# Extra matrix columns in place of a removal turn, and GpSimd rows scaled by a broadcast tensor_tensor

**Trace summary.** One profiled execution on the slowest core, in us unless ns is written; L12 is line 12 of the kernel. 1 busy time (PEld: TensorE's weight loads), 2 busy tenths in 40 slices (PEclk: granted clock), 3 DMA queues, 4 the chain that ended last, 5 costly groups with the idle time before them and its releaser, 6 DMA issues.

```text
span 468.3 us, 9032 instructions; the slowest of 8 cores (456.6 to 468.3 us)
## 1 busy us (share of the span) xinstructions
PE 417.0 (89%) x2396; PEld 323.2 (69%) x2396; DVE 324.3 (69%) x1421; ACT 276.8 (59%) x987; POOL 191.7 (41%) x601
## 2 busy tenths in 40 slices
PE   1899999999999799979989999999989998998994
PEld 1688777677677565858756666676767785957983
DVE  4777899878888742695768757865875666534555
ACT  2755676766666623455677647765545553367674
POOL 0256767766676600454555645654550000000110
PEclk9998999989999955785999969987999999999998
DMA  7980000000000000000000000000000000000001
GB/s 172 281 228 7 2 2 2 1 2 2 1 2 1 2 1 1 0 2 2 1 2 0 4 1 2 0 3 1 2 1 1 2 0 1 2 0 0 2 1 45
DMA packets 6914, 9.17 MB, mean 20 GB/s; under 512 B 672, under 2 KB 3664, under 8 KB 6864
## 3 DMA queue, kind: packets, MB, share of 16 engines
q1 hardware_dynamic: 6626, 8.44, 6.4%
q10 hardware_dynamic: 238, 0.16, 0.5%
HBM read 8.02 MB, written 0.52 MB: 18 GB/s over the span
## 4 chain that ended last, share of the span: by engine, by line
PE 49%; POOL 13%; DVE 11%; ACT 10%; issue 8%; SPq 7%; DMA 0%; POOLq 0%; DVEq 0%; ACTq 0%
PE bank L1170 5%; PE bank L552 4%; SPq L417 3%; PE bank L542 3%; POOL reflectors L1775 3%; PE bank L1178 2%; PE bank L694 2%; PE bank L704 2%; SPq L420 2%; PE bank L715 2%; PE bank L532 2%; PE bank L963 2%; POOL h_rows_sb L1757 2%; POOL hv L1765 2%; PE bank L695 2%
## 5 line engine op out<-in xcount | busy, mean ns | idle before, releaser
L694 PEld LDWEIGHTS bank<-hv,reflectors 1*128 1x128 f32 x122 | 18.9, 194 | 34.1 <-issue 17.1
L1839 POOL COPY hid_t<-feat_t 128x128 f32<-128x128 f32 (+1 forms) x10 | 4.3, 463 | 91.6 <-DVE feat_t L2474 91.6
L1775 POOL TENSOR_SCALAR reflectors<-h_rows_sb,hv 1x127 f32<-1x127 f32 (+31 forms) x64 | 35.3, 551 | 6.0
L542 PE MATMUL bank<-at,w_t 128*128 128x512 f32 x64 | 37.3, 668 | 0.0
L1757 POOL TENSOR_SCALAR h_rows_sb<-h_rows_sb,hv 1x126 f32<-1x126 f32 (+60 forms) x61 | 33.0, 541 | 2.7 <-DVE h_rows_sb L2151 0.2
L704 PE MATMUL bank<-u_t,pair 128*128 128x127 f32 (+62 forms) x126 | 28.1, 307 | 6.0 <-ACT u_t L1470 6.0
L1751 POOL TENSOR_TENSOR hv<-reflectors,hv 1x1 f32<-1x1 f32 x62 | 11.5, 186 | 50.6 <-DVE hv L2147 45.1
L704 PEld LDWEIGHTS bank<-u_t,pair 128*128 128x128 f32 x126 | 22.1, 212 | 12.0 <-ACT pair L1463 8.5
L1685 ACT ACTIVATE hid_t<-bank,gate_b 128x128 f32<-128x128 f32 (+3 forms) x72 | 26.2, 423 | 6.9 <-PE bank L1178 4.0
L715 PE MATMUL bank<-h_rows_sb 1*128 1x127 f32 (+61 forms) x124 | 28.0, 307 | 1.8 <-DVE h_rows_sb L2120 1.6
L694 PE MATMUL bank<-hv,reflectors 1*128 1x1 f32 x122 | 24.2, 265 | 4.0 <-DVE reflectors L2113 4.0
(11 more groups left out here) (432 smaller groups left out, 1290.4 us busy)
## 6 DMA issues: line engine op xcount, KB each, us to landing
con<-in_constants SPq DMA_DIRECT2D x1, 579.5 KB, 4.3
out<-x SPq DMA_DIRECT2D x2, 256.0 KB, 2.3
w_nat<-in_L_gnn_W SPq DMA_DIRECT2D x2, 128.0 KB, 7.4
e_int<-in_L_gnn_src ACTq DMA_DIRECT2D x1, 128.0 KB
l_w<-in_L_gnn_W SPq DMA_DIRECT2D x2, 64.0 KB
wg<-in_L_gnn_Wg SPq DMA_DIRECT2D x2, 64.0 KB
adj_n<-in_adj SPq DMA_DIRECT2D x1, 64.0 KB, 4.7
x<-in_x SPq DMA_DIRECT2D x4, 0.5 KB, 10.9
```

Of the source, the lines that this page charges most:

```text
L542: mm(l0_mid[k][:, :], w_t[:, WB_W1 + k, :], at[n % 2][:, :, :], start=True, stop=True).then_inc(s["l0_hid"], 1)
L694: mm(h_ct, raw(h), before(h, FACTOR), start=True, stop=False)
L1775: pool.tensor_scalar(reflectors[:, h % 4, 1, k:P], pv(h)[:, k:P], scalar(h, LIVE), None, ALU.mult)\
```

**Old kernel.**

| what | value |
|---|---|
| time, median of 3 runs | 475.01 us (471.89 to 477.37) |
| the profiled execution, span of its slowest core | 468.3 us |
| PE / DVE / ACT / POOL busy | 417.0 / 324.3 / 276.8 / 191.7 us |
| POOL scaling the row for `h_p` (L1757), mean of one | 541 ns x61 |
| POOL scaling the kept row (L1775), mean of one | 551 ns x64 |
| POOL tensor_scalar of one element (L1740), mean of one | 259 ns x62 |
| mean granted TensorE clock, core 0 | 0.921 |

**Computes.**

```python
def _L1_gnn_ref(features, A, W1, b1, W2, b2):
    deg = jnp.sum(A, axis=0) + jnp.sum(A, axis=1) - jnp.diagonal(A)
    d_inv_sqrt = jnp.where(deg > 0, jax.lax.rsqrt(deg), 0.0)
    L = jnp.diag(deg) - A
    L_norm = d_inv_sqrt[:, None] * L * d_inv_sqrt[None, :]
    _, U = jnp.linalg.eigh(L_norm)
    agg = jnp.einsum('mn,bnd->bmd', U.T, features)
    h = jax.nn.relu(agg @ W1 + b1)
    out = h @ W2 + b2
    return jnp.einsum('nm,bmd->bnd', U, out)

x = _layernorm(x + _L0_gnn_ref(x, adj, ...))   # batch norm over all 64 graphs
x = _layernorm(x + _L1_gnn_ref(x, adj, ...))   # eigenvectors
x = _layernorm(x + _L2_gnn_ref(x, ...))        # edge attention
x = _layernorm(x + _L3_gnn_ref(x, adj, ...))   # graph convolutions, LSTMs
```

**Modification.** The removal turn, its solve and the second product of `pe_col` are gone; every turn holds four steps, also the polished ones. In steps 0 to 32 the matrix has 34 more columns, which carry the part of the isolated nodes through the same reflectors; at step 32 one product with these columns takes the shift out. The small constant that the second product of `pe_col` added is now a bias of the ScalarE copy. `pool_scaled` and `pool_kept` scale their rows by tensor_tensor with a broadcast scalar. The pieces of the first layer stand in the same places of the turns, and now in the ninth turn too, with one aggregation behind the second rows and one behind the third; the filler products of `kept_busy` are not called any more.

```diff
-STEPS_BEFORE = 32
+SHIFT_UNTIL = 32
+TRACKED = SHIFT_UNTIL + 2
...
 def steps_of(turn):
-    if turn < STEPS_BEFORE // 4:
-        return list(range(4 * turn, 4 * turn + 4)) + [None]
-    if turn == STEPS_BEFORE // 4:
-        return [STEPS_BEFORE] + [None] * 4
-    first = STEPS_BEFORE + 1 + sum(5 if t in POLISHED else 4 for t in range(STEPS_BEFORE // 4 + 1, turn))
-    fifth = first + 4 if turn in POLISHED and first + 4 < HALF else None
-    return [first + n for n in range(4)] + [fifth]
+    return range(4 * turn, 4 * turn + 4)
...
+def tracked_until(step):
+    return P + TRACKED if step <= SHIFT_UNTIL else P
...
             def pe_col(h):
-                mm(h_ct, raw(h), before(h, FACTOR), start=True, stop=False)
-                mm(h_ct, con[0:1, C_TINY + P - 1 - k:C_TINY + 2 * P - 1 - k], ones[0:1, 0:1], start=False, stop=True).then_inc(s["h_ct"], 1)
+                mm(h_ct, raw(h), before(h, FACTOR), start=True, stop=True).then_inc(s["h_ct"], 1)
...
             def pe_rows(h):
-                mm(bank[5][:, k:P], pair[:, h:h + 2 * P - 1:2], a_sb[:, k:P], start=True, stop=True).then_inc(s["h_rows"], 1)
-                if h != STEPS_BEFORE - 1:
-                    mm(h_mat[:, k:P], ident, a_sb[:, k:P], start=True, stop=False)
+                n = tracked_until(h)
+                mm(bank[5][:, k:n], pair[:, h:h + 2 * P - 1:2], a_sb[:, k:n], start=True, stop=True).then_inc(s["h_rows"], 1)
+
+            def pe_matrix_again(h):
+                k, n = h + 1, tracked_until(h + 1)
+                mm(h_mat[:, k:n], ident, a_sb[:, k:n], start=True, stop=False)
+
+            def pe_shifted(h):
+                if h < SHIFT_UNTIL:
+                    pe.wait_ge(s["h_z"], h + 1)
+                    mm(h_mat[:, P:P + TRACKED], raw(h), z_step(h), start=False, stop=False)
+                if h == SHIFT_UNTIL:
+                    pe.wait_ge(s["basis_turned_sb"], 1)
+                    pe_matrix_again(h)
+                    mm(h_mat[:, h + 1:P], z_t[:, :], z_scaled[:, h + 1:P], start=False, stop=False)
...
+            def pe_shifted_turned(h):
+                if h != SHIFT_UNTIL:
+                    return
+                pe.wait_ge(s["h_z"], h + 1)
+                mm(h_zt, a_sb[:, P:P + TRACKED], ident, start=True, stop=False)
+                mm(h_zt, z_step(h), raw(h), start=False, stop=True).then_inc(s["basis_pe"], 1)
...
             def jacobi_turn(i):
...
                 pe_rows(h1)
-                behind_second_rows(i)
+                pe_again(h1)
+                aggregate(a_tile(i, 0))
+                hidden(a_before(i, 1), 1)
+                out(b_tile(i - 1, 1), 1)
+                out(b_tile(i - 1, 2), 0)
                 pe_col(step_after(h1))
+                pe_shifted(h1)
                 pe_rank(h1)
...
                 if i in POLISHED:
-                    pe_rows(h4)
                     kept_warm(i + 1, E)
                     pe_v(i)
                     weights_beside(i, 1)
-                    pe_col(step_after(h4))
-                    pe_rank(h4)
...
-            def removal_turn(i):
...
             def act_column(h):
                     act.wait_ge(s["h_ct"], h + 1)
-                    f(c_col(h), h_ct, ACT.Copy, scale=con[:, C_FROM + h:C_FROM + h + 1]).then_inc(s["h_col"], 1)
+                    f(c_col(h), h_ct, ACT.Identity, scale=con[:, C_FROM + h:C_FROM + h + 1],
+                      bias=con[:, C_FAINT + h:C_FAINT + h + 1]).then_inc(s["h_col"], 1)
...
             def act_copied(h):
+                if h == SHIFT_UNTIL:
+                    act.wait_ge(s["basis_pe"], AT_SHIFTED)
+                    f(z_t[:, :], h_zt, ACT.Copy)
+                    f(z_scaled[:, :], h_zt, ACT.Copy, scale=-SHIFT).then_inc(s["basis_turned_sb"], 1)
                 act.wait_ge(s["h_rank"], h + 1)
-                f(a_sb[:, h + 2:P], h_mat[:, h + 2:P], ACT.Copy).then_inc(s["h_copied"], 1)
+                n = tracked_until(h + 1)
+                f(a_sb[:, h + 2:n], h_mat[:, h + 2:n], ACT.Copy).then_inc(s["h_copied"], 1)
...
             def pool_scaled(h):
-                    pool.tensor_scalar(p_row(h)[:, k:P], pv(h)[:, k:P], before(h, SIGMA), None, ALU.mult).then_inc(s["h_p"], 1)
+                    pool.tensor_tensor(p_row(h)[:, k:P], pv(h)[:, k:P], before(h, SIGMA).broadcast_to([1, P - k]), ALU.mult)\
+                        .then_inc(s["h_p"], 1)
...
             def pool_kept(h):
-                pool.tensor_scalar(reflectors[:, h % 4, 1, k:P], pv(h)[:, k:P], scalar(h, LIVE), None, ALU.mult)\
+                pool.tensor_tensor(reflectors[:, h % 4, 1, k:P], pv(h)[:, k:P], scalar(h, LIVE).broadcast_to([1, P - k]), ALU.mult)\
                     .then_inc(s["h_pv_kept"], 1)
...
+            def pool_z(h):
+                if h > SHIFT_UNTIL:
+                    return
+                pool.wait_ge(s["h_a_row"], h + 1)
+                if h > 1:
+                    pool.wait_ge(s["h_rank"], h - 1)
+                pool.tensor_scalar(z_step(h), a_row(h)[:, P:P + TRACKED], scalar(h, INVERSES + 1), -1.0, ALU.mult, ALU.mult)\
+                    .then_inc(s["h_z"], 1)
```

More of the change, by code:

```diff
@@ L46 @@
 FAINT = 1e-9
-REMOVAL = STEPS_BEFORE // 4
-A_FIRST, B_FIRST, C_AT = 1, REMOVAL + 1, SWEEPS - 1
-A_PER, B_PER = TILES // REMOVAL, 3
+A_TURNS = 8
+A_FIRST, B_FIRST, C_AT = 1, A_TURNS + 1, SWEEPS - 1
+A_PER, B_PER = TILES // A_TURNS, 3
 FIN_BASE = 3 * OWN_T
@@ L99, in steps_of @@
 def steps_of(turn):
-    if turn < STEPS_BEFORE // 4:
-        return list(range(4 * turn, 4 * turn + 4)) + [None]
-    if turn == STEPS_BEFORE // 4:
-        return [STEPS_BEFORE] + [None] * 4
-    first = STEPS_BEFORE + 1 + sum(5 if t in POLISHED else 4 for t in range(STEPS_BEFORE // 4 + 1, turn))
-    fifth = first + 4 if turn in POLISHED and first + 4 < HALF else None
-    return [first + n for n in range(4)] + [fifth]
-FRESH = (0, STEPS_BEFORE)
+    return range(4 * turn, 4 * turn + 4)
 def step_after(step):
-    return None if step is None or step in (STEPS_BEFORE - 1, HALF - 1) else step + 1
+    return None if step == HALF - 1 else step + 1
+def tracked_until(step):
+    return P + TRACKED if step <= SHIFT_UNTIL else P
 def a_tile(turn, k):
-    return A_PER * (turn - A_FIRST) + k if A_FIRST <= turn <= REMOVAL else None
+    return A_PER * (turn - A_FIRST) + k if A_FIRST <= turn <= A_TURNS else None
 def a_before(turn, k):
-    return a_tile(turn - 1, k) if turn <= REMOVAL else None
+    return a_tile(turn - 1, k)
 def b_tile(turn, k):
@@ L565, in l0_turned, with aggregate, hidden, out @@
                 t.then_inc(s["l0_turned"], 1)
[L567 to L579, removed]
+            def aggregate(n):
                 if n is not None:
                     l0_aggregate(n)
[L582 to L593, removed]
-                if n is not None:
[L595 to L606, removed]
-                if n is not None:
[L608 to L612, removed]
+            def hidden(n, k):
+                if n is not None:
+                    l0_hidden(n, k)
+            def out(n, k):
+                if n is not None:
+                    l0_out(n, k)
             def kept_busy(i):
-                if i >= B_FIRST:
-                    if i == B_FIRST:
-                        pe.wait_ge(s["l0_hid_sb"], 2 * TILES)
+                if i > B_FIRST:
                     mm(bank[7][:, 0:E], ident, con[:, 0:E], start=True, stop=True)
@@ new lines, in pe_kept_turned, with pe_kept_products @@
+            def pe_kept_turned():
+                for slot in range(4):
+                    pe.wait_ge(s[f"h_kept{slot}"], 16 * HALF // 4)
+                tr(k_big[:, 0:HALF], kept[0:HALF, 0, :], con[0:HALF, 0:HALF])
+                tr(k_big[:, HALF:P], kept[0:HALF, 1, :], con[0:HALF, 0:HALF]).then_inc(s["basis_pe"], 1)
+            def pe_kept_products():
+                pe.wait_ge(s["basis_turned_sb"], 2)
+                mm(k_n, wy_t[:, HALF:P], wy_t[:, 0:HALF], start=True, stop=True)
+                mm(k_nt, wy_t[:, 0:HALF], wy_t[:, HALF:P], start=True, stop=True).then_inc(s["basis_pe"], 1)
@@ L805, in first_turn @@
                 pe_col(h1)
+                pe_shifted(h0)
                 pe_rank(h0)
@@ L826, in first_turn @@
                 pe_y(0)
+                pe_v1(0)
                 pe_rows(h3)
+                pe_again(h3)
                 kept_fast(2, 2)
@@ L835, in jacobi_turn @@
             def jacobi_turn(i):
-                h0, h1, h2, h3, h4 = steps_of(i)
-                if i != B_FIRST:
-                    pe_rows(h0)
-                else:
-                    kept_fast(4, 2)
+                h0, h1, h2, h3 = steps_of(i)
+                pe_rows(h0)
+                pe_again(h0)
                 turn_ended(i - 1)
-                in_front_of_w(i)
+                hidden(a_before(i, 1), 0)
+                out(b_tile(i - 1, 1), 0)
                 pe_w(i)
+                pe_shifted_turned(h0)
                 pe_col(step_after(h0))
+                pe_shifted(h0)
                 pe_rank(h0)
```

(187 more changed lines are left out.)

328 lines of the change are left out of this document (76 added, 252 removed).

**Predicted.** The kernel was taken as a chain of sixteen eigenvector turns, the first eight 92% PE-busy, with a serial solve in the removal turn. Terms -13, -7, -9, -6 and +10 us sum to -25 us: 450 us, range 436 to 463.

**Effect.** New time over old: 0.9413, so faster.

The kernel takes 450.91 us (median of 4 runs, 444.22 to 453.35) against 475.17 us before (471.89 to 477.37). The ratio is 0.9413, with a 95% interval of 0.9314 to 0.9511: about 28 us less. The ratios of this document leave out executions in which one die ran at a lower clock than the other, the medians do not, and so the two differ by some us (two of these four executions, the profiled one among them, were such).

What follows compares the result with a forecast made beforehand.

Steps and rivals of the forecast that it cites:

- The removal turn becomes a turn like the others: Turn between the first eight and last seven, read as a serial solve: 32.9 to about 19.5 us, so -13 us.
- The fifth steps: Three of the last turns lose a fifth step, about -2.5 us each, -7 us together.
- The cheaper step: Every step: -9 us for the column's second product on PE and -6 us for the GpSimd row scaling, -15 us.
- the column's second product: On PE ahead of the next rows, lost in every step: -0.15 us net over 63 steps, -9 us.
- the GpSimd rows: Row scaling by tensor_tensor, 551 ns to an estimated 400; about a third of 0.3 us saved per step shows: -6 us.
- The new columns: 34 more columns for 33 steps, with thin product, longer copies and GpSimd row: about 0.4 us a step, +10 us.
- A time of about 482 us: Other side: added PE and GpSimd work on the path (26 us), lower clock from ninth turn (+10); slower by over 1%: 0.03.

**Why the prediction was right.**

The time came out at 450.9 us where 450 us was forecast. The main cause of the gain is that the removal turn and the three fifth steps are gone. The two step edits alone (a column by one product and a bias, and the cheaper GpSimd rows), put on the kernel before, gave a ratio of 0.9775. The even schedule with the same step edits and without the new columns gave 0.9330: the schedule is worth 4.5%, 21 us. The mean over the eight cores from the start of turn 2 to that of turn 15 tells the same order: 267.7 us before, 260.4 with the step edits, 241.3 with the even schedule too, 245.6 with the columns as well. The ninth turn alone went from 33.1 to 16.9 us, and to 20.3 us with the columns. The even schedule also moves pieces of the first layer into the ninth turn and drops the filler products of `kept_busy`; no run takes these apart from the solve.

- The removal turn becomes a turn like the others, forecast at -13 us (32.9 to 19.5). It measured 33.1 to 20.3 us, but 3.4 of the 20.3 are the new columns', which the forecast booked elsewhere; without them it was 16.2 us less. I had read its 32.9 us as a serial solve; nearly 10 us of it were the clock. It ran at 0.50 on five of eight cores, after TensorE had idled 2.49 us, and in 23.5 us on two cores at 1.00. With filler products in that gap, and nothing else changed, all eight cores took 22.6 to 23.8 us in it, and the kernel's ratio was 0.9848. So the size came out near, and the cause was incomplete: of the schedule's 21 us about 7 are clock, and the other 14 are the solve's chain and the fifth steps. The 7 are less than the 10, since four cores lost the clock again in later turns.
- The fifth steps, forecast at -7 us: the three turns went from 70.5 to 64.8 us, -5.7 us, the clock's part included.
- The cheaper step, forecast at -15 us (-9 for the column's second product, -6 for the GpSimd rows): a ratio of 0.9775 with both alone, -11 us. In turns 2 to 7 the split was wrong. With the single product alone they took 107.1 us, against 107.3 before; with the cheaper rows as well 103.3. There GpSimd was on the path ahead of TensorE, and work taken from TensorE could not show, while the rows gave 3.8 us in 24 steps, 0.16 us a step, where 0.1 was forecast. For the whole kernel the split stays open: the single product alone gave a ratio of 0.9793 (0.9666 to 0.9919), about 10 us, none of it in turns 2 to 7, and no run has the rows alone.
- The new columns, forecast at +10 us: mis-sized. Leaving them out moves the ratio from 0.9413 to 0.9330, 4 us, though these two intervals overlap, and the mean of turns 2 to 14 by 4.3 us. Turns 2 to 7 rose by only 0.3 us each, because the rows made cheaper on GpSimd made room for the new one. The larger part of the cost, 3.4 us, sits in turn 8 (16.9 to 20.3 us), which waits for the product that takes the shift out and where the clock dipped on five cores.
- The sum of the last two items was forecast at -5 us and came to about -7: the two errors went opposite ways and nearly cancelled. To that extent the closeness of 450 is luck.
- A time of about 482 us was given for the case that all the added work lands on the path (26 us) and the turns from the ninth on lose clock (10 us). By the forecast's own terms that adds up to 476 us. The added work came to 4 us, as said above, and the loss of clock in the later turns did not come: turn 12 took 22.2 to 22.3 us on three cores before and 17.8 us on all eight after. The mean clock of a quiet core over the whole span rose from 0.94 to 0.97.

That GpSimd was on the path can be read from the chain of waits of turn 3 of the kernel before, on core 5 (start us, us, what), of whose 17.65 us 9.4 lie on GpSimd and 0.3 on TensorE:

```profile
76.08 0.67 POOL reflectors L1775
...
79.27 0.60 POOL h_rows_sb L1757
...
81.89 0.59 POOL reflectors L1775
...
83.56 0.58 POOL h_rows_sb L1757
```

The same places after the change, with the new row among them:

```profile
80.18 0.32 POOL xs L1694
...
81.88 0.36 POOL reflectors L1684
...
83.30 0.36 POOL h_rows_sb L1665
```

Two rows lost 0.43 us together per step and the new one took 0.32 us, so in the first 33 steps GpSimd paid for the new row with its own cheaper ones, and from 86.28 us on that chain runs mostly through TensorE: in this turn 3.3 us of it lie on GpSimd and 10.1 on TensorE. With the rows slowed down again after the change, turn 3 of core 2 has 9.9 us on GpSimd and 1.5 on TensorE.

On the clock, the Trainium skill, TensorE: Matmul & The Clock Gate, Part 1, says that the array's clock is gated to half when the engine idles and that "activity releases the throttle". The fall agrees: here the clock fell on all eight cores within about 2 us of the end of the gap of 2.49 us, and with the gap filled it stayed at 1.00 through it. The release agrees less well: core 1 ran at 0.50 for 27 us, with TensorE recorded as busy for 26.2 of them. Why it did is not shown.

**What to carry to other kernels.**

Before a serial stretch is priced, look at the clock it ran at on every core: two cores at full clock showed that nearly 10 of its 33 us were not its own work. Then follow these cores to the end before the 10 us are counted as a gain: both lost the same time in turns 11 to 14. A stretch that is short of work for TensorE can pay twice, in its chain and in the clock. An even schedule removed both prices from the ninth turn, and not everywhere. Core 0 after the change idles in turn 9 for 2.28 us, runs at 0.50 right behind, and takes 25.4 us for this turn, where turns 10 to 14 take 17.8 to 19.7:

```profile
192.84 0.58 PE L660 MATMUL bank<-hv,reflectors 1*128 1x1 f32 x2 [2.28 <-DVE reflectors L2028]
```

```profile
193.00:206.00 13.00, 11.99 (x47) 10.48 (x47) 8.77 (x38) 6.01 (x23) 4.49 (x19) 0.50 0.01 2
```

No run fills that gap. When an edit lightens two engines, ask in each stretch which of the two is on the chain, and price only that one.

**What the runs showed of the hardware.**

- Here a tensor_tensor on GpSimd with a broadcast scalar was faster than a tensor_scalar with its scalar in memory: on one partition with some 100 to 120 elements 0.36 and 0.37 us against 0.57 and 0.59 us. The groups of GpSimd from 59 to 147 us, core 5, before and then after (line, operation, shapes, count, then busy us, mean ns, idle us before):

```profile
L1757 POOL TENSOR_SCALAR h_rows_sb<-h_rows_sb,hv 1x118 f32<-1x118 f32 (+19 forms) x20 | 11.4, 572 | 1.0
L1775 POOL TENSOR_SCALAR reflectors<-h_rows_sb,hv 1x118 f32<-1x118 f32 (+18 forms) x19 | 11.1, 585 | 1.8
```

```profile
L1684 POOL TENSOR_TENSOR reflectors<-h_rows_sb,hv 1x118 f32<-1x118 f32 (+19 forms) x20 | 7.5, 374 | 1.5
L1665 POOL TENSOR_TENSOR h_rows_sb<-h_rows_sb,hv 1x118 f32<-1x118 f32 (+19 forms) x20 | 7.1, 357 | 0.6
...
L1694 POOL TENSOR_SCALAR xs<-xs,hv 1x34 f32<-1x34 f32 x20 | 6.5, 324 | 0.0
```

The Trainium skill, GPSIMD Engine Reference, 4.1 Engine selection, calls one-input operations roughly line-rate there and two-input ones about twice as slow as VectorE. These rows go the other way for a multiplication by a scalar, and the measurement decides: even 34 elements cost 0.32 us as a tensor_scalar, though that one multiplies twice.

- Cores with one and the same program and the same gap of 2.49 us part ways: core 1 stays at 1.2 GHz for 27 us, with TensorE recorded as busy for 26.2 of them, and core 5 for about 3 us. A mean over cores hides this, and the slowest core sets the time. Core 1 over these 27 us (length, PE, PEld, DVE, ACT, POOL busy, clock, DMA):

```profile
163.40:190.40 27.00, 26.22 (x98) 18.29 (x99) 10.44 (x40) 8.72 (x33) 4.66 (x14) 0.50 0.00 1
```
